# Attention inside a fused layer: q, k and v in four column groups, scores in four row groups, across as one block diagonal product

## The chip, the cores and the metric

The kernel runs on all 8 NeuronCores of one Trainium2 chip, the same program on each. A core has TensorE (PE, matmuls into PSUM), VectorE (DVE), ScalarE (ACT), GpSimd (POOL), and SyncE (SP), which issues the loads and stores. The metric is device time in microseconds of the slowest core; "us" is microseconds throughout.

## What is computed

One layer on 4 sequences of 2048 tokens with 256 channels, in float32. Attention has one head of 16 (repeated 16 times ahead of the projection), no softmax, and a causal mask that sets scores to zero. A mixture of experts follows: 2 shared and 16 routed experts, 4 chosen per token. Each half adds its input and ends in a LayerNorm.

```
qkv = ids @ qkv_w.T + qkv_b                       # 3 x 16 columns
q, k, v = split(qkv, 3)
wei = where(tril, q @ k.T, 0)
out = tile(wei @ v, 16) @ proj_w.T + proj_b
x = layernorm(x + out)
x = layernorm(x + experts(x))                     # gelu(x @ up) * gate @ down, 18 experts
```

## The kernel before

Each core has 1024 tokens of one sequence (half of it), in two tiles of 512 (p = 0, 1), each in four chunks of 128. As there is no softmax, what earlier tokens give is a 16 x 16 state, the sum of k v^T; a core with the second half of a sequence gets it from the 1024 prefix tokens (two prefix tiles of 512), the others multiply it by zero. So a chunk's output is a product *within* the chunk (masked scores times v) plus one *across* (q times the state ahead of it).

Every engine's program is written out by hand, in order, with semaphores; an instruction that waits holds up all behind it on its engine. SP issues the loads in this order: kvq (weights and biases of q, k, v), the two halves of x_t for tile 0 (x transposed, channels on partitions, 256 tokens each), two prefix tiles (into x_tok's memory), proj_rout, x_t for tile 1, then the expert weights in chunks.

The stretch that the change touches, with the lines of before:

- `warm` (L560) and `keep` (L566) are matmuls on zeros whose result nobody reads. `WARM = (9, 2, 4)`: nine run at the start, two between the two halves of tile 0's projection, four behind it.
- `front_qkv` (L579): q, k and v of a half tile, 48 columns of weights, in two blocks of 64 PSUM partitions, each block 128 tokens wide; eight products per tile, accumulated over two halves of the channels, all in one bank. An f32 product shows in the trace as two PE instructions.
- the bias is added on the way out of PSUM, one pass for each block: q by ACT `front_q` (L385), k/v by DVE `front_kv` (L933) for tile 0 and by ACT (L392) for tile 1. q_t and kv_t then hold 16 and 32 partitions by 512 tokens. q_t has a 17th row of ones; with it the state brings the bias row of the projection.
- `front_tok` (L602): four transposes give k and v with tokens on partitions; two copies (ACT for tile 0, DVE for tile 1).
- `front_scores` (L656): four products with 16 rows of contraction into one bank. DVE masks them in two passes (L955).
- `prefix_kv` (L609), in four column groups of 32 partitions; its bias pass on ACT, `prefix_tok` (L615, a transpose for each prefix tile), a copy on ACT, and `prefix_state` (L621), which sums the state with `front_ds` (L641, L644: what the chunks of the tile add).
- `front_within` (L664) and `front_across` (L671): four products each, in column groups. `residual` (L692) puts x into PSUM by transposes, `front_proj` (L700) adds the projection on top, as three products of high and low parts; o is split into them by ACT (L435) and DVE (L962).
- the first LayerNorm of tile 0: bn_stats and moments on DVE (L904), the root on POOL (L357), and the normalised x: chunks 0, 1 and 3 by ACT (`centre` L417, `scale` L423), chunk 2 by DVE (L1087).
- `front_x1t` (L712) transposes it, ACT takes it out of PSUM as x1t_hi (L441), and from there the experts run: `up` (L749) and `down` (L767).

The PSUM banks are eight tensors (m0 to m2, acc0, acc1, up_ps0 to 2) that the stages of the front share.

## Time and profile before

| what | value |
|---|---|
| median of 3 runs | 140.68 us (139.75 to 141.08) |
| the profiled execution's own time | 139.39 us |
| its span, slowest core (7) | 137.7 us; the eight cores 137.0 to 137.7 |
| busy, PE / DVE / ACT / POOL | 129.8 / 82.7 / 69.5 / 18.7 us |
| DMA | 16.80 MB, most of it in the first 27 us |

The span runs from a core's first to its last instruction; the time lies 1.7 us above it in this execution. Views of the profile give microseconds from the span's start. In a timeline a row is a group of instructions from the first start to the last end; in the chain that ended last, a row is only the part of the time in which that group was what the end waited for.

### The profile page before, as it was taken

What the parts mean: (1) busy time and instruction counts of PE and PEld (TensorE: products, weight loads), DVE (VectorE), ACT (ScalarE), POOL (GpSimd) and SP (SyncE); (2) the same over time, 40 slices, a digit from 0 to 9 for tenths busy, and PEclk for the clock granted to TensorE, in tenths of its full rate; (3) what the DMA queues carried; (4) which work ended last, traced back from release to release, by engine and by line L of the source; (5) the groups of instructions that cost most, each with busy time, mean ns of one, the idle gap of its engine ahead of it and who ended that gap; (6) DMA issues with size and microseconds to landing.
All of it is one profiled execution on the core that took longest, in us unless ns stands there. A gap on an engine that the chain in (4) does not pass through costs nothing.

```text
span 137.7 us, 2419 instructions; the slowest of 8 cores (137.0 to 137.7 us)
## 1 busy us (share of the span) xinstructions
PE 129.8 (94%) x918; PEld 113.9 (83%) x918; DVE 82.7 (60%) x203; ACT 69.5 (51%) x123; POOL 18.7 (14%) x29
## 2 busy tenths in 40 slices
PE   6999999999899999999999999999999999999920
PEld 6877776778788999888889998999889998999920
DVE  2025278898966968752955435679554544545491
ACT  4034598989946445639364543353534444353100
POOL 7000035949200000000000000022000000000040
PEclk9999999999999999999999999999999999999998
DMA  5899999500899800180001378951300000000004
GB/s 93 206 297 310 315 335 331 199 5 10 170 134 294 312 8 0 19 290 0 0 0 38 121 271 279 307 217 48 112 0 0 0 0 0 5 2 0 0 0 152
DMA packets 6363, 16.80 MB, mean 122 GB/s; under 512 B 816, under 2 KB 1840, under 8 KB 6352
## 3 DMA queue, kind: packets, MB, share of 16 engines
q1 hardware_dynamic: 6352, 16.65, 40.4%
q8 instruction: 7, 0.11, 0.3%
q14 instruction: 4, 0.03, 0.1%
HBM read 15.53 MB, written 1.11 MB: 121 GB/s over the span
## 4 chain that ended last, share of the span: by engine, by line
PE 84%; DVE 9%; ACT 2%; issue 1%; POOL 1%; DVEq 0%; POOLq 0%
PE up_ps L749 30%; PE acc L767 19%; PE m L767 17%; PE up_ps L560 4%; PE up_ps L566 2%; DVE ln_stats L904 2%; DVE x_tok L925 1%; PE m L712 1%; DVE up_lo L887 1%; PE m L579 1%; DVE pre_ln L1018 1%; POOL ln_rstd L357 1%; PE m L621 1%; ACT x1t_hi L441 1%; DVE out_tok L925 1%
## 5 line engine op out<-in xcount | busy, mean ns | idle before, releaser
L1027 DVE TENSOR_TENSOR h_lo<-h_gelu,h_hi 128x512 fp32r<-128x512 f32 x36 | 24.7, 689 | 19.5 <-ACT h_hi L473 19.3
L473 ACT ACTIVATE h_hi<-h_gelu 128x512 fp32r<-128x512 f32 x36 | 22.7, 630 | 24.6 <-DVE h_gelu L1036 16.6
L462 ACT ACTIVATE h_gelu<-up_ps 128x512 f32<-128x512 f32 x36 | 21.2, 593 | 21.0 <-PE up_ps L749 20.1
L1036 DVE TENSOR_TENSOR h_gelu<-h_gelu,gates 128x512 f32<-128x512 f32 x32 | 22.0, 689 | 14.5 <-ACT h_gelu L462 13.5
L749 PE MATMUL up_ps<-x1t_hi,up_hi 128*128 128x512 f32 x72 | 28.7, 399 | 0.0
L749 PE MATMUL up_ps<-x1t_hi,up_lo 128*128 128x512 f32 x72 | 28.4, 395 | 0.0
L749 PE MATMUL up_ps<-x1t_lo,up_hi 128*128 128x512 f32 x72 | 22.4, 392 | 0.0
L357 POOL TENSOR_TENSOR ln_rstd<-ln_var_eps,mhalf 128x2 f32<-128x2 f32 (+2 forms) x8 | 6.2, 792 | 111.8 <-DVE ln_var_eps L914 111.8
L767 PE MATMUL acc<-dn_hi,h_hi 128*128 128x256 f32 x72 | 20.4, 283 | 0.5 <-DVE x_tok L925 0.5
L767 PE MATMUL m<-dn_hi,h_lo 128*128 128x256 f32 x72 | 20.4, 283 | 0.0
L767 PE MATMUL m<-dn_lo,h_hi 128*128 128x256 f32 x72 | 20.4, 283 | 0.0
L767 PE MATMUL acc<-dn_lo,h_hi 128*128 128x256 f32 x72 | 20.4, 283 | 0.0
L767 PE MATMUL acc<-dn_hi,h_lo 128*128 128x256 f32 x72 | 20.4, 283 | 0.0
L767 PE MATMUL m<-dn_hi,h_hi 128*128 128x256 f32 x72 | 20.3, 282 | 0.0
L749 PEld LDWEIGHTS up_ps<-x1t_lo,up_hi 128*128 128x128 f32 x72 | 13.4, 188 | 3.1
L749 PEld LDWEIGHTS up_ps<-x1t_hi,up_hi 128*128 128x128 f32 x72 | 13.6, 189 | 2.1 <-POOL up_lo L351 0.2
L749 PEld LDWEIGHTS up_ps<-x1t_hi,up_lo 128*128 128x128 f32 x72 | 13.6, 189 | 1.9
L767 PEld LDWEIGHTS acc<-dn_hi,h_hi 128*128 128x128 f32 x72 | 13.7, 191 | 1.4 <-issue 0.9
L767 PEld LDWEIGHTS m<-dn_hi,h_hi 128*128 128x128 f32 x72 | 13.8, 191 | 0.7
L767 PEld LDWEIGHTS m<-dn_lo,h_hi 128*128 128x128 f32 x72 | 13.8, 191 | 0.6
L767 PEld LDWEIGHTS acc<-dn_lo,h_hi 128*128 128x128 f32 x72 | 13.7, 191 | 0.5
L767 PEld LDWEIGHTS m<-dn_hi,h_lo 128*128 128x128 f32 x72 | 13.8, 191 | 0.0
(164 smaller groups left out, 159.8 us busy)
## 6 DMA issues: line engine op xcount, KB each, us to landing
gates<-gate_dram SPq DMA_DIRECT2D x16, 512.0 KB, 9.2
gates<-up_t SPq DMA_DIRECT2D x5, 384.0 KB, 12.4
gates<-down_t SPq DMA_DIRECT2D x5, 384.0 KB, 13.0
x_t<-xt SPq DMA_DIRECT2D x4, 256.0 KB, 6.5
x_tok<-xt_prefix SPq DMA_DIRECT2D x2, 512.0 KB, 6.7
out<-out_tok SPq DMA_DIRECT2D x3, 256.0 KB, 2.6
h_gelu<-up_t SPq DMA_DIRECT2D x1, 384.0 KB, 8.9
h_gelu<-down_t SPq DMA_DIRECT2D x1, 384.0 KB, 9.4
```

The source lines that it names most:

```text
L357: pool.tensor_tensor(ln.rstd[:, a:b], ln.var_eps[:, a:b], mhalf[:, a:b], ALU.pow)\
L441: act.activation(x1t_hi[:, p, h, :], ps[:, :], ACT.Copy).then_inc(x1hi_done, 1)
L462: act.activation(h_gelu[:, (NE * t + u) % NHG, :], up_ps[u % NUP][:, :], ACT.Gelu).then_inc(gelu_done, 1)
L473: act.activation(h_hi[:, u % RING, :], h_gelu[:, g % NHG, :], ACT.Copy).then_inc(hi_done, 1)
L560: pe.matmul(ps[:, 0:P], of, of, start=True, stop=True)
L566: pe.matmul(ps[:, :], h_hi[:, RING - 1, 0:P], h_hi[:, RING - 1, :], start=True, stop=True)
L749: mm = pe.matmul(up_ps[u % NUP][:, :], w[:, u, h, :], x1t[:, t, h, :], start=n == h == 0 and w is up_hi, stop=n == 1 and h == KH - 1)
L767: mm = pe.matmul(summed_up(t, c), a[:, u % RING, tokens[c]], b[:, u, :], start=u == n == place == 0, stop=u == NE - 1 and n == 2 and last)
L904: dve.bn_stats(ln.stats[:, c, :], sums(c)).then_inc(ln.stats_done, 1)
L925: dve.tensor_scalar(dst[:, c, :], sums(c), ln.moments[:, c, 0:1], ln.rstd[:, c:c + 1], ALU.subtract, ALU.mult).then_inc(ln.done, 1)
L1027: dve.tensor_tensor(h_lo[:, u % RING, :], h_gelu[:, (NE * t + u) % NHG, :], h_hi[:, u % RING, :].bitcast(F32), ALU.subtract).then_inc(lo_d ...
L1036: dve.tensor_tensor(held, held, gates[:, r, :], ALU.mult)\
```

## The change

q is no longer computed with k and v. For each tile there are two sets of eight products, one for k and v, one for q, each in four column groups: chunk c lands in partitions 32c to 32c + 31, so kv_t and q_t become 128 x 128 with a chunk for each 32 partitions. The weights of q are padded to 32 columns with zeros, and the bias column of q holds the one that used to be written by a memset. So there is one bias pass for each of the two (q: ACT, k/v: DVE for tile 0, ACT for tile 1), and one transpose of 128 x 128 gives all tokens of k and v; the copies behind it are ACT's for both tiles.

The four score products of tile 0 run with their 16 rows at partitions 0, 32, 64 and 96, each into a bank of its own; four banks are one tensor, `quad`, so that a mask pass reads two of them. Tile 1 has two banks, and its products run in two pairs, the second of which waits for the first. The state of a chunk is written to its own 32 rows and 32 columns of a 128 x 128 block, four small writes instead of one, and across is one product for all chunks.

Around it: PE's wait for the first half of x_t is gone, it waits for both; `WARM` is ten in a row, and the fillers behind are one, two and three instead of four and six. `front_proj(0)` stands ahead of the projection of tile 1, not behind it. The first two residual transposes of tile 0 come ahead of the state sum, and the second prefix transpose behind its first half. Of the normalised chunks of tile 0 two go to ACT and two to DVE, and DVE masks tile 1 ahead of them.

```
-WARM = (9, 2, 4)
+WARM = 10
...
-        acc = [bank(f"acc{i}") for i in range(2)]
-        up_ps = [bank(f"up_ps{i}") for i in range(NUP)]
-        m0, m1, m2 = (bank(f"m{i}") for i in range(3))
+        quad = ctx.enter_context(nc.psum_tensor("quad", [P, NCH, 512], F32))
+        in_quad = [quad[:, i, :] for i in range(NCH)]
+        m0, m2 = in_quad[0], in_quad[2]
+        acc = [in_quad[1], bank("acc1")]
+        up_ps = [in_quad[3]] + [bank(f"up_ps{i}") for i in range(1, NUP)]
+        m1 = bank("m1")
...
-        BY_ACT = (0, 1, 3)
+        BY_ACT = (0, 1)
...
             def front_q(p):
-                act.wait_ge(qkv_ps, p + 1)
-                for g in range(NB):
-                    rows = slice(g * BLOCK + KV, g * BLOCK + QKV)
-                    act.activation(block_tokens(q_t[0:HS, :], g), block_rows(att[p][QKV_PS], g, KV, QKV), ACT.Identity,
-                                   bias=b_kvq[rows, :]).then_inc(q_done, 1)
+                act.wait_ge(q_ps, p + 1)
+                act.activation(q_t[:, :], att[p][Q_PS][:, 0:P], ACT.Identity, bias=b_q).then_inc(q_done, 1)
...
-                act.activation(state[0:HS, :, 0:HS], ps[:, 0:NCH, :], ACT.Copy).then_inc(state_done, 1)
+                for c in range(NCH):
+                    act.activation(state[c * QD:c * QD + HS, c, 0:HS], ps[:, c, :], ACT.Copy).then_inc(state_done, 1)
...
+            def project(p, ps, part):
                 for h in range(KH):
-                    for g in range(NB):
-                        mm = pe.matmul(att[p][QKV_PS][g * BLOCK:g * BLOCK + QKV, c * P:(c + 1) * P], w_kvq[:, h, 0:QKV],
-                                       x_block(p, h, c * NB + g), start=h == 0, stop=h == KH - 1)
+                    for c in range(NCH):
+                        mm = pe.matmul(ps[heads_at[c], 0:P], w_kvq[:, h, part * QD:(part + 1) * QD], x_block(p, h, c),
+                                       start=h == 0, stop=h == KH - 1)
                 return mm
             def front_qkv(p):
+                pe.wait_ge(xt_in[p], 32)
+                if p == 1:
+                    pe.wait_ge(wst_split, 1)
+                project(p, att[p][KV_PS], 0).then_inc(kv_ps, 1)
+                if p == 1:
+                    pe.wait_ge(state_done, NCH)
+                    pe.wait_ge(before_done, 1)
+                project(p, att[p][Q_PS], 1).then_inc(q_ps, 1)
...
-                for c in range(NCH):
-                    mm = pe.transpose(att[p][TOKENS][:, c * KV:(c + 1) * KV], kv_t[:, tokens[c]], ident[0:KV, 0:KV])
-                mm.then_inc(tok_ps, 1)
+                pe.transpose(att[p][KV_PS][:, P:2 * P], kv_t[:, :], ident[:, :]).then_inc(tok_ps, 1)
...
+                def product(ps, place, c):
+                    rows = slice(c * QD, c * QD + HS)
+                    return pe.matmul(ps[:, place * P:(place + 1) * P], kv_t[rows, :], q_t[rows, :], start=True, stop=True)
+                if p == 0:
+                    for c in range(NCH):
+                        mm = product(in_quad[c], 0, c)
+                    mm.then_inc(scores_ps, 1)
+                else:
                     pe.wait_ge(o_split, 1)
+                    for n in range(2):
+                        pe.wait_ge(scores_ps, n + 1)
+                        for i, ps in enumerate(scores1_ps):
+                            mm = product(ps, n, 2 * n + i)
+                        mm.then_inc(scores_ps, 1)
...
-                for c in range(NCH):
-                    mm = pe.matmul(att[p][OUT][heads_at[c], 0:P], state[:, c, :], q_t[:, tokens[c]], start=False, stop=True)
-                mm.then_inc(ot_ps, 1)
+                pe.matmul(att[p][OUT][:, 0:P], state[:, :, :].rearrange("p c j -> p (c j)"), q_t[:, :],
+                          start=False, stop=True).then_inc(ot_ps, 1)
```

How the order of instructions changes shows best in the programs themselves. PE at the start of the program, up to the prefix, before; up_ps, m, acc and quad are PSUM banks, v_tok and h_hi hold zeros here, and x4 means four in a row:

```order
L560 MATMUL up_ps<-v_tok 128x128 x9
L579 MATMUL m<-x_t,kvq_sb 48x128 x4
L560 MATMUL up_ps<-v_tok 128x128 x2
L579 MATMUL m<-x_t,kvq_sb 48x128 x4
L566 MATMUL up_ps<-h_hi 128x512 x4
L602 MATMUL up_ps<-ident,kv_t 128x32 x4
L656 MATMUL m<-q_t,kv_t 128x128 x4
L609 MATMUL up_ps<-x_tok,kvq_sb 32x128 x16
```

The same place now, with the lines of the changed kernel:

```order
L549 MATMUL up_ps<-v_tok 128x128 x10
L568 MATMUL acc<-x_t,kvq_sb 32x128 x8
L568 MATMUL up_ps<-x_t,kvq_sb 32x128 x8
L555 MATMUL quad<-h_hi 128x512
L586 MATMUL acc<-ident,kv_t 128x128
L639 MATMUL quad<-q_t,kv_t 128x128 x4
L592 MATMUL up_ps<-x_tok,kvq_sb 32x128 x16
```

The half-tile projection that stood between the fillers is gone; two full sets follow the ten fillers, and the four score products go to the four banks of quad.

DVE from the last moments of tile 0's LayerNorm to the state of tile 1, before:

```order
L914 TENSOR_SCALAR ln_var_eps<-ln_moments 128x2
L920 TENSOR_SCALAR neg_mean<-ln_moments 128x2
L939 COPY k_tok<-up_ps 128x64
L940 COPY v_tok<-up_ps 128x4x16
L1087 TENSOR_SCALAR x_tok<-m,ln_moments,ln_rstd 128x256
L955 TENSOR_TENSOR scores<-acc,causal 128x256 x2
L949 TENSOR_TENSOR state<-up_ps,before 16x4x16
```

And now:

```order
L907 TENSOR_SCALAR ln_var_eps<-ln_moments 128x2
L945 TENSOR_TENSOR scores<-acc,causal 128x2x128
L945 TENSOR_TENSOR scores<-up_ps,causal 128x2x128
L918 TENSOR_SCALAR x_tok<-quad,ln_moments,ln_rstd 128x256
L918 TENSOR_SCALAR x_tok<-quad,ln_moments,ln_rstd 128x256
L934 TENSOR_TENSOR state<-up_ps,before 16x16
```

The two token copies have gone to ACT, the masks stand ahead of the normalised chunks, of which there are two, and the state is written in four instructions (the last row and three more).

## Rows read from the trace of the kernel before

**Rows 1.** The page: the chain by engine, and the granted clock in 40 slices.
```profile
PEclk9999999999999999999999999999999999999998
...
PE 84%; DVE 9%; ACT 2%; issue 1%; POOL 1%; DVEq 0%; POOLq 0%
```

**Rows 2.** Chain in order of time, core 7: start us, us, engine, tile, line.
```profile
1.12 4.21 PE up_ps L560 x18
5.33 1.03 PE m L579 x8
6.36 1.07 PE up_ps L560 x4
7.43 0.57 PE m L579 x8
...
9.59 0.97 PE m L656 x8
10.56 1.01 PE up_ps L609 x32
```

**Rows 3.** Timeline of PE on core 3: start us, us, engine, line, out<-in, shapes.
```profile
5.25 0.64 PE L579 MATMUL m<-x_t,kvq_sb 128*48 128x128 f32 x8
...
9.74 1.19 PE L609 MATMUL up_ps<-x_tok,kvq_sb 128*32 128x128 f32 x32
```

**Rows 4.** Span and mean granted clock by core.
```profile
core 3: 137.0 us, clock 0.992
...
core 7: 137.7 us, clock 0.997
```

**Rows 5.** Timeline of SP, core 7: two loads in each row.
```profile
1.24 0.89 SPq L305 DMA_DIRECT2D x_t<-xt  x2
2.17 0.90 SPq L307 DMA_DIRECT2D x_tok<-xt_prefix  x2
```

**Rows 6.** Second load of each of these pairs: size, us from issue to landing.
```profile
x_t<-xt SPq DMA_DIRECT2D x1, 256.0 KB, 5.1
...
x_tok<-xt_prefix SPq DMA_DIRECT2D x1, 512.0 KB, 7.4
```

**Rows 7.** Chain in order of time, core 7, continued.
```profile
14.49 0.22 PE m L692 x2
...
14.93 0.35 PE acc L671 x8
...
15.87 1.01 PE up_ps L579 x16
...
17.44 1.59 PE up_ps L566 x6
...
21.25 0.30 PE up_ps L644 x8
...
22.09 1.09 ACT x1t_hi L441 x2
```

**Rows 8.** Timeline of PE, core 7: first and last of four projection products.
```profile
16.81 0.38 PE L700 MATMUL m<-w_hi,o_hi 32*128 32x256 f32 x1
...
16.82 0.39 PE L700 MATMUL up_ps<-w_hi,o_hi 32*128 32x256 f32 x1
```

**Rows 9.** Timeline of ACT, core 7.
```profile
8.14 0.96 ACT L385 ACTIVATE q_t<-m,kvq_sb 16x256 f32<-16x256 f32 x2 [5.84 <-PE m L579]
...
14.16 0.21 ACT L411 ACTIVATE state<-m 16x64 f32<-16x64 f32 x1 [1.25 <-PE m L621]
...
15.35 0.28 ACT L435 ACTIVATE o_hi<-acc 128x128 fp32r<-128x128 f32 x1 [0.43 <-PE acc L671]
```

**Rows 10.** Timeline of DVE, core 7.
```profile
17.49 0.43 DVE L904 BATCH_NORM_STATS2 ln_stats<-m 128x6 f32<-128x256 f32 x1 [1.54 <-PE up_ps L700]
...
20.85 0.54 DVE L1087 TENSOR_SCALAR x_tok<-m,ln_moments,ln_rstd 128x256 f32<-128x256 f32 x1 [0.56 <-POOL ln_rstd L357]
21.31 0.74 DVE L955 TENSOR_TENSOR scores<-acc,causal 128x256 f32<-128x256 f32 x2
```

More of the change, by code:

```diff
@@ L99, in build @@
         w_kvq = kvq_sb[:, 0:KH * QKV].rearrange("p (k m) -> p k m", k=KH)
-        b_kvq, b_pre, follows = (kvq_sb[:, KH * QKV + i:KH * QKV + i + 1] for i in range(3))
+        b_kv, b_q, follows = (kvq_sb[:, KH * QKV + i:KH * QKV + i + 1] for i in range(3))
         w_hi, w_lo = (sb(n, [P, C], F32R) for n in ("w_hi", "w_lo"))
         lg_t = sb("lg_t", [LG, T])
-        q_t, kv_t = sb("q_t", [HS + 1, T]), sb("kv_t", [KV, T])
+        q_t, kv_t = sb("q_t", [P, P]), sb("kv_t", [P, P])
         k_tok, v_tok = sb("k_tok", [P, NCH, HS]), sb("v_tok", [P, NT, NCH, QD])
@@ L115, in build @@
         before = sb("before", [HS, HS])
[L116 removed]
+        state = sb("state", [P, NCH, QD])
         o_hi, o_lo = (sb(n, [P, P], F32R) for n in ("o_hi", "o_lo"))
@@ L303, in _ @@
             sp.dma_start(kvq_sb[:, :], kvq).then_inc(kvq_in, 16)
-            for n, half in enumerate((xt0_in, xt_in[0])):
-                sp.dma_start(x_t[:, 0, n], xt[0, n]).then_inc(half, 16)
+            for n in range(NB):
+                sp.dma_start(x_t[:, 0, n], xt[0, n]).then_inc(xt_in[0], 16)
             for i in range(NT):
@@ L507, in _ @@
             split(0, 0)
+            front_kv(1)
             front_q(1)
-            front_kv(1)
-            centre(0)
-            centre(1)
-            scale(0)
-            scale(1)
-            centre(3)
-            scale(3)
+            front_tok(1)
+            for c in BY_ACT:
+                centre(c)
+            for c in BY_ACT:
+                scale(c)
             front_x1(0)
@@ L948, in front_state @@
                 dve.wait_ge(before_done, 1)
-                dve.tensor_tensor(state[0:HS, :, 0:HS], ps[:, 0:NCH, :],
-                                  before[:, :].unsqueeze(1).to_broadcast([HS, NCH, HS]), ALU.add).then_inc(state_done, 1)
+                for c in range(NCH):
+                    dve.tensor_tensor(state[c * QD:c * QD + HS, c, 0:HS], ps[:, c, :], before[:, :], ALU.add)\
+                        .then_inc(state_done, 1)
             def front_mask(p):
-                dve.wait_ge(scores_ps, NCH * (p + 1))
-                for a, b in PAIRS:
-                    dve.tensor_tensor(scores[:, a:b, :],
-                                      att[p][SCORES][:, a * P:b * P].rearrange("p (c t) -> p c t", c=b - a),
-                                      causal[:, :].unsqueeze(1).to_broadcast([P, b - a, P]), ALU.mult).then_inc(masked, 1)
+                dve.wait_ge(scores_ps, 2 * p + 1)
+                for n, (a, b) in enumerate(PAIRS):
+                    if p == 0:
+                        out, ps = scores[:, a:b, :], quad[:, a:b, 0:P]
+                    else:
+                        out = scores[:, n::2, :]
+                        ps = scores1_ps[n][:, 0:2 * P].rearrange("p (c t) -> p c t", c=2)
+                    dve.tensor_tensor(out, ps, causal[:, :].unsqueeze(1).to_broadcast([P, 2, P]), ALU.mult).then_inc(masked, 1)
             def front_o(p):
@@ L1068, in _ @@
             dve.memset(v_tok[:, 1], 0.0).then_inc(v_zeros, 1)
-            dve.memset(q_t[:, :], 1.0).then_inc(ones_done, 1)
             dve.wait_ge(kvq_in, 16)
-            dve.tensor_tensor(b_kept[:, :], b_pre, follows, ALU.mult).then_inc(b_kept_done, 1)
+            dve.tensor_tensor(b_kept[:, :], b_kv, follows, ALU.mult).then_inc(b_kept_done, 1)
             front_kv(0)
@@ L1080, in _ @@
             front_o(0)
-            for i in range(2):
-                front_moments(0, i)
-                negate_means(i)
-            front_tok(1)
-            dve.wait_ge(ln1.rstd_done, NCH)
-            dve.tensor_scalar(x1_tok[:, 0, 2, :], projected(0, 2), ln1.moments[:, 2, 0:1], ln1.rstd[:, 2:3],
-                              ALU.subtract, ALU.mult).then_inc(ln1.done, 1)
+            front_moments(0, 0)
+            negate_means(0)
+            front_moments(0, 1)
             front_mask(1)
+            normalise(ln1, 0, *PAIRS[1], lambda c: projected(0, c), x1_tok[:, 0])
             front_state(1)
@@ L1175 @@
         own = np.ascontiguousarray(x[seq, half * SHARE:(half + 1) * SHARE])
-        columns = np.stack([block_b, np.tile(kvq_b[:KV], NCH), np.full((P,), half)], axis=1)
+        columns = np.stack([np.tile(kvq_b[:KV], NCH), np.tile(np.concatenate([kvq_b[KV:], ones]), NCH),
+                            np.full((P,), half)], axis=1)
         in_maps.append({"xt": tiles_t(own, HALF).reshape(NT, NB, P, KH, HALF), "xt_prefix": tiles_t(x[seq, :PRE], T),
```

138 lines of the change are left out of this document (53 added, 85 removed).

## Prediction

> **What bounds it now.** I read the page first: the chain that ended last is 84% TensorE (PE) [rows 1], so the end moves by what PE's stream is shifted. The chain in order of time shows where a shift can come from: from x1t_hi at 22.09 on [rows 7], PE runs up and down products that the change touches neither in form nor in order, on any engine; ahead of it stand 22 us of start-up, attention and the first LayerNorm. So I ask one thing: how much earlier or later does x1t_hi come on the slowest core? The end follows it one for one: the router, the weight splits and the second LayerNorm hang on it in an unchanged order.
>
> Inside the 22 us the chain names PE nearly all the time, but part of that is filler: the eighteen and the four L560 and the six L566 compute nothing [rows 2, 7]. What really ends last is read from the other views. At the start it is the load of x: the second half of x_t is issued at about 1.24 + 0.45 = 1.69 and lands 5.1 later, at 6.8 [rows 5, 6]. Next are the prefix tiles: the second is issued at about 2.62 and lands 7.4 later, at 10.0 [rows 5, 6]. Core 7 is at L609 only at 10.56, just behind that landing. Core 3 comes to L609 at 9.74, and its run, 1.19 in the timeline from the first start to the last end, is longer than core 7's 1.01 in the chain: on core 3 the second tile is already about to be waited for [rows 2, 3].
>
> Why is core 3 ahead? The page's clock row reads full in every slice but the last [rows 1], yet core 7's first L579 group took 1.03 and the second 0.57 for the same eight instructions [rows 2]. So its clock was at the lower of its two levels (1.2 GHz) through the first group and rose to 2.4 GHz during the four L560 behind it. Core 3 runs even its first group in 0.64, the last instruction's latency included: it was up by 5.25 [rows 3]. On both, PE had been busy without a break since 1.12. Core 3's span is 137.0, core 7's 137.7 [rows 4]: the late clock is worth about 0.7, and the slowest core is one whose clock rises late.
>
> **The change, step by step, on core 7 with a clock that is up in time.** Ten L560, two instructions each at 4.21 / 18, end at 1.12 + 4.68 = 5.8 [rows 2]. Nothing is projected any more from the first half of x_t, and the two L560 in the middle are gone: PE stands from 5.8 until the second half is in, at 6.8 (6.85, as kvq has 131 columns in place of 99 ahead of it). k/v and q are then eight products each in four column groups; L609 is that form, 32 instructions in 1.01 [rows 2], so 0.5 for each of the two: 7.9. Before, the last group ended at 8.0, so nothing is gained yet. DVE's memset of q_t and ACT's wait for it go, the memset of state grows to 128 rows: all lie under the same load of x, and would cost nothing until that came below 3 us.
>
> Bias of q: two 16x256 passes took 0.96 together; one 128x128 pass lies between 0.28 (L435, a plain copy of that shape) and 0.48 (one of the two) [rows 9]. I take 0.36, the copy's length plus part of the difference: done at about 8.4, with the lag to ACT. The transpose of k/v, one for four, lies beside it. Scores: eight instructions in a row took 0.97 [rows 2]. In row groups the ceiling is 0.97, the floor a quarter, 0.24. I take 0.3, because four L700 products, also of 32 rows each into separate banks, begin within 0.01 of each other [rows 8]. The Trainium skill, "TensorE: Matmul & The Clock Gate", Part 3, has products in distinct 32-row groups run side by side and gives 3.07 times for four; by it, an estimate, the scores would take 0.32. Masks: 0.74 for both [rows 10], done near 9.7. The first prefix pass fits beside them.
>
> Up to here the chain is some 1.5 us shorter, but the second prefix pass cannot begin before its tile is in, at 10.05; it ends at 10.55, against 10.56 + 1.01 = 11.57 now: 1.0 left on core 7. On a core like 3 next to nothing is left, as it stands at that tile already.
>
> From there to the first bn_stats core 7 takes 17.49 - 11.57 = 5.9 [rows 2, 10]. Four terms change it. (a) The second prefix transpose now stands behind the first half of the state sum, so its copy on ACT is no longer overlapped: between 0.1 (a transpose, half of L692's 0.22) and 0.4 (with a copy of L435's shape, 0.28, behind it) [rows 7, 9]; I take 0.4, since PE has only L644 (0.30 [rows 7]) to run meanwhile and the state sum's second half waits. (b) Four state copies for one: three more, between nothing and 0.21 each [rows 9]; I take 0.1, half, as a quarter of the columns leaves mostly overhead that overlaps: +0.3. (c) Across is one product of two instructions, priced by L692's 0.22, for eight in 0.35 [rows 7]: -0.1. (d) The 1.01 of the second tile's projection leaves the place ahead of front_proj [rows 7]; the wait for the split of o that it partly covered now shows, about 0.2, with that projection and ACT's biases queued behind it: -0.8. In sum -0.2: bn_stats begin at about 16.2, 1.3 earlier than 17.49.
>
> From bn_stats to L1087 is 20.85 - 17.49 = 3.36 [rows 10], DVE and GpSimd work that stays: 19.55. One chunk moves from ACT to DVE: two normalise passes of 0.54 end at about 20.55, and the masks that now stand ahead of them (0.74) fit under GpSimd's rstd. PE from the end of the projection (16.2 + 1.01 = 17.2) runs two fillers 0.55, scores in two pairs of which the second waits for the first 0.8, outer products 0.4 (L644 and the one before it), three fillers 0.8, two pairs of transposes 0.5 each, and between them the products with v 0.4 (as L671) [rows 7]: 4.0, so 21.2, later than DVE. front_x1t now also waits for the masks, which are done by then. The halving of ACT's bias passes (four of 0.48 become two of 0.36) doesn't come out: PE's order and DVE end last. x1t_hi comes at about 21.5 in place of 22.09: **0.6 earlier on core 7, about nothing on a core like 3**.
>
> **The clock.** That holds if the clock is up. But PE's pause lies at 5.8 to 6.85, and core 7's clock rose in just about that stretch, with PE never idle before. The Trainium skill, "TensorE: Matmul & The Clock Gate", Part 1, calls the lower clock the default that sustained activity releases; by that rule a pause during warm-up puts the rise off. If a core stays at the lower level until its prefix passes, k/v and q cost 0.5 more each (1.03 against 0.57 [rows 2]) and the scores 0.3; filler and transpose lie beside ACT's bias. The two prefix passes then run from about 10.2 and 10.75, the second 0.7 later than 10.05, and x1t_hi comes at 22.2, 0.1 later than now. The time is that of the slowest of eight cores, so one such core is enough, and before already had one with a late rise.
>
> **Forecast: no measurable change.** Best case -0.4 (all eight clocks up in time: 137.7 to about 137.3, the early cores' level plus the scatter of the second tile's landing), likeliest +0.1. The profiled execution took 139.39 at a span of 137.7; the median of the three runs is 140.68, 1.3 above it. I carry the difference over: 140.68 + 0.1 = 140.8.
>
> **Rivals.**
> *Slower:* the clock of one core stays low through the state sum as well, to about 14. Each us that PE's work takes at full rate costs up to one more, the other engines' part nothing; with 0.4 to 0.6 of the three us behind 10.8 (an estimate) that is 1.1 to 1.8 on top: 141.9 to 142.6. For it: PE meets waits there in which it stands again. Against: at the lower rate its work fills them, and core 3's clock rose after less than 4.2 us of unbroken work [rows 3]. It decides once the low level lasts past 12. Chance 0.18.
> *Faster:* what I call covered comes through. If (a) and (b) cost their lower ends (-0.6) and PE's fillers end before the operands, x1t_hi follows DVE by the 0.7 that it does now (22.09 - 20.85 - 0.54): 20.55 - 0.6 + 0.7 = 20.65, 1.4 earlier, and the time is 139.3. Against: cores like 3 set the next limit at 137.0, unless their later part shrinks as well. Chance 0.14.
> *Row groups don't run side by side:* 0.7 more for the first tile, which the wait for the second prefix tile swallows (masks done at 10.4), and 0.25 for each pair in the second: 140.8 + 0.5 = 141.3. L700's rows speak against it. With the forecast and the best case (140.3) it makes up no change, chance 0.68.
>
> **Range and chances.** About 1% (1.4 us) is what a measurement of this kernel can tell from no change. The cases around the forecast run from 140.3 to 141.3; the lower ends of (a), (b) and the bias take 0.8 more off. I reach to 139.5 below and into the clock rival above, 142.3, and leave 2 in 10 outside. Faster by over 1%: 0.14; within: 0.68; slower: 0.18.
>
> **What would show it.** The two projection groups of the first tile: 0.5 each if the clock is up, 1.0 if not, core by core. A wait of PE for x_t of about 1 us from 5.8. The second prefix pass beginning at its landing (near 10.1) or later. Masks done near 9.7. First bn_stats near 16.2; x1t_hi near 21.5 on a core with an early clock and 22.2 with a late one. I am wrong if x1t_hi comes before 20.9 on the slowest core, or if groups behind 12 still take twice their time.

## The result and the profile after

The changed kernel takes 141.87 us (median of 20 runs, 141.10 to 144.17), the kernel before, run beside it, 140.93 (20 runs). The ratio is 1.010, with a 95% interval of 1.0069 to 1.0132: **about 1% slower**. The profiled execution took 141.55 at a span of 139.8 on core 3. Executions more than 1.5% above the fastest of the same kernel, or with one half of the chip over 1% longer than the other at a lower clock, are left out of the ratios.

The page, which shows core 3: the granted clock in 40 slices and the chain by engine, against [rows 1].

```profile
PEclk9965999999999999999999999999999999999996
...
PE 78%; DVE 10%; DMA 4%; ACT 3%; issue 1%; POOL 1%; SPq 1%; DVEq 0%; POOLq 0%
```

The clock row has a dent in its third and fourth slice (7 to 14 us) that [rows 1] does not have, and DMA is now in the chain. Span and mean granted clock of each core, against [rows 4]:

```profile
core 0: 137.3 us, clock 0.996
...
core 3: 139.8 us, clock 0.967
...
core 6: 137.2 us, clock 0.993
core 7: 139.6 us, clock 0.990
```

Before, the eight cores lay within 0.7 of each other. Now cores 0 and 6 are where the early cores were, cores 3 and 7 are over 2 us later, and the other four lie between (138.0 to 138.6). The timeline of PE tells why. First core 6 (start us, us, engine, line, out<-in, shapes, count, and in brackets the idle time ahead and what ended it); L549 is the filler that was L560, L568 the projection (L579), L639 the scores (L656), L592 the prefix passes (L609), L702 the transposes of x1 (L712).

```profile
1.12 4.63 PE L549 MATMUL up_ps<-v_tok 128*128 128x128 f32 x20 [1.12 <-DVE v_tok L1055]
6.68 0.65 PE L568 MATMUL acc<-x_t,kvq_sb 128*32 128x128 f32 x16 [0.92 <-DMA x_t<-xt]
7.11 0.65 PE L568 MATMUL up_ps<-x_t,kvq_sb 128*32 128x128 f32 x16
...
8.30 0.50 PE L639 MATMUL quad<-q_t,kv_t 16*128 16x128 f32 x8
...
10.00 0.65 PE L592 MATMUL up_ps<-x_tok,kvq_sb 128*32 128x128 f32 x16 [0.23 <-DMA x_tok<-xt_prefix]
...
15.61 0.39 PE L689 MATMUL quad<-w_hi,o_hi 32*128 32x256 f32 x4 [0.69 <-DVE o_lo L950]
...
20.25 0.27 PE L702 MATMUL m<-ident,x_tok 128*128 128x128 f32 x1
```

The same on core 7, whose clock was never up before the pause:

```profile
6.68 1.08 PE L568 MATMUL acc<-x_t,kvq_sb 128*32 128x128 f32 x16 [0.93 <-DMA x_t<-xt]
7.51 1.11 PE L568 MATMUL up_ps<-x_t,kvq_sb 128*32 128x128 f32 x16
...
9.49 0.81 PE L639 MATMUL quad<-q_t,kv_t 16*128 16x128 f32 x8
10.23 1.94 PE L592 MATMUL up_ps<-x_tok,kvq_sb 128*32 128x128 f32 x32
...
13.78 0.80 PE L604 MATMUL m<-kv_pre 128*16 128x80 f32 x8
...
15.21 0.73 PE L604 MATMUL m<-kv_pre 128*16 128x80 f32 x8
```

Core 1 has the same rows up to the scores, but there the clock rose at 10.12, just ahead of its prefix passes:

```profile
6.68 1.08 PE L568 MATMUL acc<-x_t,kvq_sb 128*32 128x128 f32 x16 [0.93 <-DMA x_t<-xt]
7.51 1.11 PE L568 MATMUL up_ps<-x_t,kvq_sb 128*32 128x128 f32 x16
...
10.20 1.08 PE L592 MATMUL up_ps<-x_tok,kvq_sb 128*32 128x128 f32 x32
```

And on core 3, whose clock was up by 4.4, so that its ten fillers ended at 5.15, 0.6 sooner than on core 6, and PE stood for longer:

```profile
1.12 4.03 PE L549 MATMUL up_ps<-v_tok 128*128 128x128 f32 x20 [1.12 <-DVE v_tok L1055]
7.12 0.65 PE L568 MATMUL acc<-x_t,kvq_sb 128*32 128x128 f32 x16 [1.96 <-DMA x_t<-xt]
7.55 0.92 PE L568 MATMUL up_ps<-x_t,kvq_sb 128*32 128x128 f32 x16
...
10.08 1.94 PE L592 MATMUL up_ps<-x_tok,kvq_sb 128*32 128x128 f32 x32
...
13.63 1.18 PE L604 MATMUL m<-kv_pre 128*16 128x80 f32 x8
...
15.44 0.73 PE L604 MATMUL m<-kv_pre 128*16 128x80 f32 x8
```

Its granted clock, in windows (window and its length; behind the comma the busy us of PE, of its weight loads PEld, of DVE, ACT and POOL, then the granted clock, the DMA share and GB/s):

```profile
5.00:7.00 2.00, 0.15 (x2) 0.00 (x0) 0.00 (x0) 0.00 (x0) 0.00 (x0) 1.00 0.98 298
7.00:9.00 2.00, 1.89 (x34) 1.35 (x34) 0.35 (x1) 0.37 (x1) 0.00 (x0) 0.70 1.02 327
9.00:11.00 2.00, 2.00 (x30) 1.38 (x32) 0.71 (x2) 0.34 (x2) 0.00 (x0) 0.50 0.92 268
```

0.50 is 1.2 of 2.4 GHz. Core 3 does its first projection group at full rate (0.65), the second partly at the low rate (0.92; the clock fell at 7.78), and from then on everything at the low rate, until within its first L604 (13.63). Core 7 is low from its first group on, also until within its first L604. Both pay 2.4 to 2.6 us: x1t_hi comes at 24.31 on core 3 and 24.10 on core 7, at 21.72 on core 6. Core 1, low until 10.12, has it at 22.52, and core 4, where the clock fell at 8.47 and was back at 11.88, at 23.08. Cores 2 and 5 ran at the full rate from the projection on and have it at 22.53 and 22.38: their second prefix tile was in at 10.83 and 10.67 only. Before, no core's clock fell again until the last 3 us, and x1t_hi came between 21.35 and 22.09.

Behind the prefix passes, core 6 on ScalarE (answering [rows 9]):

```profile
13.61 0.77 ACT L402 ACTIVATE state<-m 16x16 f32<-16x16 f32 x4 [0.70 <-PE m L604]
...
21.72 0.60 ACT L432 ACTIVATE x1t_hi<-m 128x512 fp32r<-128x512 f32 x1 [2.19 <-PE m L702]
```

and on VectorE ([rows 10]):

```profile
8.95 0.76 DVE L945 TENSOR_TENSOR scores<-quad,causal 128x256 f32<-128x256 f32 x2 [1.22 <-PE quad L639]
...
16.28 0.76 DVE L897 BATCH_NORM_STATS2 ln_stats<-quad 128x6 f32<-128x256 f32 x2 [0.73 <-PE quad L689]
...
19.12 0.42 DVE L945 TENSOR_TENSOR scores<-acc,causal 128x256 f32<-128x256 f32 x1 [0.36 <-PE up_ps L639]
19.46 0.41 DVE L945 TENSOR_TENSOR scores<-up_ps,causal 128x256 f32<-128x256 f32 x1
19.79 0.98 DVE L918 TENSOR_SCALAR x_tok<-quad,ln_moments,ln_rstd 128x256 f32<-128x256 f32 x2
```

So on a core whose clock stays up the first bn_stats comes 1.2 earlier than in [rows 10], but x1t_hi follows it by 5.44 (21.72 - 16.28) where it was 4.60 (22.09 - 17.49).

### The profile page after: what moved, and what is told of

The parts are those of the page before. It is cut to its first block, busy times and chain, and to the rows that moved or that the text cites. A ratio compares the mean times of both kernels' runs of the same rounds, so it can differ in the third digit from the quotient of the medians.

```text
span 139.8 us, 2434 instructions; the slowest of 8 cores (137.2 to 139.8 us)
## 1 busy us (share of the span) xinstructions
PE 128.9 (92%) x926; PEld 112.9 (81%) x926; DVE 81.9 (59%) x202; ACT 67.7 (48%) x123; POOL 18.7 (13%) x29
## 3 DMA queue, kind: packets, MB, share of 16 engines
q1 hardware_dynamic: 6352, 16.67, 40.8%
## 4 chain that ended last, share of the span: by engine, by line
PE 78%; DVE 10%; DMA 4%; ACT 3%; issue 1%; POOL 1%; SPq 1%; DVEq 0%; POOLq 0%
PE quad L757 22%; PE up_ps L739 20%; PE quad L739 10%; PE acc L757 9%; PE m L757 4%; DMA x_t<-xt 4%; DVE ln_stats L897 2%; DVE x_tok L918 1%; PE up_ps L592 1%; PE m L604 1%; DVE up_lo L880 1%; DVE pre_ln L1006 1%; PE up_ps L568 1%; POOL ln_rstd L352 1%; ACT x1t_hi L432 1%
## 5 line engine op out<-in xcount | busy, mean ns | idle before, releaser
L757 PE MATMUL quad<-dn_hi,h_hi 128*128 128x256 f32 x90 | 25.4, 282 | 0.5 <-DVE x_tok L918 0.5
L757 PE MATMUL quad<-dn_hi,h_lo 128*128 128x256 f32 x90 | 25.5, 283 | 0.0
L757 PE MATMUL quad<-dn_lo,h_hi 128*128 128x256 f32 x90 | 25.4, 283 | 0.0
L739 PE MATMUL up_ps<-x1t_hi,up_hi 128*128 128x512 f32 x48 | 19.0, 396 | 0.0
L757 PEld LDWEIGHTS quad<-dn_hi,h_hi 128*128 128x128 f32 x90 | 17.1, 190 | 2.0 <-issue 0.9
L757 PEld LDWEIGHTS quad<-dn_lo,h_hi 128*128 128x128 f32 x90 | 17.1, 191 | 1.1
L757 PEld LDWEIGHTS quad<-dn_hi,h_lo 128*128 128x128 f32 x90 | 17.2, 191 | 0.0
L757 PE MATMUL acc<-dn_hi,h_hi 128*128 128x256 f32 x36 | 10.2, 283 | 0.0
L757 PE MATMUL acc<-dn_lo,h_hi 128*128 128x256 f32 x36 | 10.2, 283 | 0.0
L757 PE MATMUL acc<-dn_hi,h_lo 128*128 128x256 f32 x36 | 10.2, 283 | 0.0
## 6 DMA issues: line engine op xcount, KB each, us to landing
h_gelu<-down_t SPq DMA_DIRECT2D x1, 384.0 KB, 10.2
```

The costliest lines, as they stand in the source:

```text
L739: mm = pe.matmul(up_ps[u % NUP][:, :], w[:, u, h, :], x1t[:, t, h, :], start=n == h == 0 and w is up_hi, stop=n == 1 and h == KH - 1)
L757: mm = pe.matmul(summed_up(t, c), a[:, u % RING, tokens[c]], b[:, u, :], start=u == n == place == 0, stop=u == NE - 1 and n == 2 and last)
```

## The experiments

Three theories stood against each other. **Pause** (theory 1 or A in the expectations): the change leaves PE idle ahead of the first projection, since nothing is projected from the first half of x_t any more and the fillers between the halves are gone; that pause keeps or pulls the clock down. **Order** (2 or B): the changed order behind the prefix passes is longer by itself. **Filler** (3 or C): filler only delays what is behind it. D, E and F came later and concern cores with an early clock.

Beside the times, one number tells the theories apart: the share of core spans over 138.4, called late here (of the kernel before, 19 in 20 spans lie at or below it). The first four runs were on a chip whose cores 4 to 7 were about 2 us longer with the kernel before as well (median span 139.2, cores 0 to 3 137.3), so there only cores 0 to 3 are counted, no ratio is given, and the times, which cores 4 to 7 set, decide nothing. (In the profile of e1 cores 4 to 7 ran at a granted clock of 0.81 from about 35 to 45 us, and from x1t_hi to the end they took 117.2 to 117.5, where cores 0 to 3 took 115.6 to 115.8.) As a span can be late for such a reason too, x1t_hi is the surer sign where there is a trace.

| run | what it is | median us, beside before | ratio (95%) | late | median span |
|---|---|---|---|---|---|
| | the change | 141.87, 140.93 | 1.010 (1.0069 to 1.0132) | 0.51 of 160 | 138.5 |
| e11 | the change, beside e9 and e10 | 141.44, 139.81 | 1.0126 (1.0075 to 1.0177) | 0.27 of 48 | 137.75 |
| e1 | 13 fillers | 142.29, 141.34 | | 0.12 of 32 | 137.5 |
| e2 | 17 fillers | 142.20, 141.34 | | 0.03 of 32 | 137.75 |
| e3 | before, with a pause | 143.37, 141.34 | | 0.54 of 24 | 138.75 |
| e4 | no filler ahead of x1t | 142.25, 141.34 | | 0.50 of 24 | 138.4 |
| e5 | 13 fillers, one between prefix passes | 141.20, 139.72 | 1.0059 (1.0012 to 1.0106) | 0.17 of 96 | 137.8 |
| e6 | 6 fillers | 142.54, 139.72 | 1.0176 (1.0097 to 1.0254) | 0.84 of 32 | 139.45 |
| e7 | half tile projected on landing | 140.15, 139.72 | 1.0024 (0.9985 to 1.0064) | 0.08 of 96 | 137.7 |
| e8 | e5, q projection moved | 140.09, 139.72 | 1.0018 (0.9973 to 1.0063) | 0.07 of 96 | 137.7 |
| e9 | e8, chunk 3 on ScalarE | 139.97, 139.81 | 1.0018 (0.9981 to 1.0055) | 0.03 of 88 | 137.5 |
| e10 | e9 with e7's start | 140.00, 139.81 | 0.9989 (0.9956 to 1.0023) | 0.06 of 96 | 137.6 |
| e12 | e10, no filler ahead of x1t | 140.72, 139.59 | 1.0056 (1.0011 to 1.0102) | 0.19 of 96 | 137.8 |
| e13 | e12, masks turned round | 140.56, 139.49 | 1.0049 (1.0007 to 1.0092) | 0.10 of 72 | 137.5 |
| | before, beside e1 to e4 | 141.34 | | 0.09 of 44 | 137.3 |
| | before, beside e5 to e8 | 139.72 | | 0.05 of 232 | 137.4 |
| | before, beside e9 to e11 | 139.81 | | 0.05 of 184 | 137.4 |
| | before, beside e12 | 139.59 | | 0.04 of 136 | 137.3 |
| | before, beside e13 | 139.49 | | 0.04 of 112 | 137.3 |

**e1 and e2: more filler.**

```diff
-WARM = 10
+WARM = 13        (e2: 17)
```

> The changed kernel with 13 products on zeros at the start instead of 10; nothing else. They end 1.3 us later at the lower clock, so PE's pause ahead of the first projection shrinks from 0.9 to 2 us to at most about 1. Theory 1 (the pause keeps or pulls the clock down, and this is what made the change slower): fewer cores with a late or fallen clock, slowest span 138 to 138.8 in place of 139.8, time about 0.5% above to 0.5% below the kernel before. Theory 2 (the changed order behind the prefix is what is longer): nothing changes, 1% slower than before. Theory 3 (the filler delays the projection): slower still by up to 0.5 us.

> The changed kernel with 17 products on zeros at the start. At the lower clock they last to about 8.4, at the full one to about 6.5 to 7, so hardly any pause is left. Theory 1: every core's clock rises once, by 8, and stays up; spans 137.0 to 137.7, time 0.5 to 1% below the kernel before. Theory 2: as the changed kernel, 1% slower. Theory 3: projection up to 1.2 us later on cores with a late clock, of which 0.7 is hidden by the wait for the second prefix tile.

With thirteen the late share of cores 0 to 3 falls from 0.6 (the change's own cores 0 to 3) to 0.12, near the 0.09 of before. In the profile of e1 all eight clocks rise once, by 6.8, none falls in the first 34 us, and x1t_hi comes at 21.4 to 22.2 on every core. With seventeen 0.03 are late; what is not late is 0.25 later (137.75 for 137.5), which is what the filler theory has right. On one core of e2's profile (core 6) the clock fell all the same, behind a pause elsewhere: PE stood from 9.26 to 10.63 for the second prefix tile, and the clock fell at 10.98.

**e3: the pause put into the kernel before.** It waits for both halves of x_t ahead of the first product and leaves out the fillers between the halves.

```diff
                     pe.wait_ge(xt0_in, 16)
+                    pe.wait_ge(xt_in[p], 16)
                     project(p, 0)
-                    warm(WARM[1], up_ps[2], v_tok[:, 0].rearrange("p c j -> p (c j)"))
-                    pe.wait_ge(xt_in[p], 16)
```

> The kernel before with one thing of the change: the first half of tile 0 is projected only when the second half is in, and the two products on zeros between the halves are gone; so PE stands from 5.3 to the landing at 6.2 to 7.3. Theory 1: clocks fall or rise late on one or more cores, slowest span 139 to 140, 1 to 1.5% slower than before. Theories 2 and 3: at most 0.6 us slower, the projection of the first half (0.5 to 1.0) now being behind the landing, partly hidden by the wait for the prefix.

With this one edit the kernel before is late about as often as the changed one (0.54 of cores 0 to 3, against 0.60), and the median span of these cores is 138.75, against 137.3 without it. Its core 0, PE:

```profile
1.12 4.21 PE L560 MATMUL up_ps<-v_tok 128*128 128x128 f32 x18 [1.12 <-DVE v_tok L1066]
6.33 1.95 PE L579 MATMUL m<-x_t,kvq_sb 128*48 128x128 f32 x16 [0.99 <-DMA x_t<-xt]
```

The pause is 0.99, and sixteen products behind it take 1.95, where core 3's first eight in [rows 3] took 0.64. x1t_hi comes at 23.1. The eight cores of this profile part by their clock: where it rose only at 9.9 to 10.6 (cores 0, 1, 3 and 5) x1t_hi comes at 23.0 to 23.7; where it was up by 5.9 and still was at x1t_hi (cores 2, 4 and 7), at 21.5 to 22.1, as in the kernel before; and on core 6, whose prefix tiles were waited for until 11.38 and 12.64 and whose clock fell at 12.23, at 26.39. None of the change's products, passes or orders is in this kernel, so the order theory can't account for it.

**e4: the filler ahead of x1t taken out of the changed kernel.**

```diff
             pe.wait_ge(q_done, 2)
-            keep(3, m1)
             front_x1t(0, (0, 1))
```

> The changed kernel without the three products on zeros ahead of the first transposes of the normalised x (0.8 us of PE). Theory 1: the loss is ahead of the prefix, so this gains 0.3 us at most (until the normalised chunks are what is waited for): still 0.7 to 1% slower than before. Theory 2 (PE's order behind the prefix is the loss): 0.6 to 0.8 us back.

Of the 0.6 to 0.8 that the order theory expected, 0.1 is won: x1t_hi follows bn_stats by 5.33 to 5.36 on the six cores whose clock was up by 7 and stayed. Its share of late spans settles nothing, as cores 0 and 1 of its profile ran at a granted clock of 0.81 from about 41 to 56 us and took 1.8 longer from x1t_hi to the end than core 2 (117.3, 115.5). On its core 5 the transposes of x1, without filler ahead of them, start hardly earlier against bn_stats (20.06 behind 16.20, 3.86) than on core 6 of the change (20.25 behind 16.28, 3.97), and PE idles for 0.64 instead; what it waits for comes back in e12. On its core 3 the clock fell at 20.56, behind such a wait (19.82 to 20.43).

**e5: thirteen fillers and one more between the prefix passes.**

```diff
-WARM = 10
+WARM = 13
...
             prefix_kv(0)
+            keep(1, m1)
             prefix_kv(1)
```

> The changed kernel with thirteen fillers ahead of the first projection in place of ten, and one more 512-column filler between the two prefix passes. Theory A (PE's pauses ahead of the scores keep the clock low or pull it down): with thirteen alone one core in eight of cores 0 to 3 still had a span over 138.4; here at most one in twenty, and in the trace every core's clock rises once, by 7, and does not fall before the end; spans of cores 0 to 3 about 137.5. Theory B (the changed order behind the prefix passes is longer by itself): spans stay at 138 and more on cores whose clock rose early. Theory C (filler only delays the work behind it): x1t_hi later by the filler's 0.3 on every core, 21.9 to 22.4, and spans 137.8.

In the profile it is as the pause theory had it: eight clocks that rise by 6.7 and stay up, spans of 137.3 to 138.1. Over twelve executions 0.17 are late (0.10 of cores 0 to 3), more than the one in twenty expected: a miss in size. And the median span is 0.4 above that of before, which filler does not cure.

**e6: less filler.**

```diff
-WARM = 10
+WARM = 6
```

> The changed kernel with six fillers in place of ten: PE's pause ahead of the first projection is longer by four fillers, 4 x 0.47 = 1.9 at the lower clock, so about 3 us in all. Theory A: nearly every core comes out of the pause at the lower clock and stays there into the state sum or beyond; more than 0.8 of the core spans lie over 138.4 (0.6 with ten), several at 139.5 and more; time about 143. Theory B: nothing changes against ten fillers, as no work is added or delayed: 141.9. Theory C: the same or a little earlier.

0.84 of the spans are late, and the ratio rises to 1.0176. Nothing is added here and eight filler instructions fewer stand ahead of the projection than in the change, for which the filler theory expected the same time or a gain. PE on core 2:

```profile
6.56 0.64 PE L568 MATMUL acc<-x_t,kvq_sb 128*32 128x128 f32 x16 [2.51 <-DMA x_t<-xt]
...
13.22 1.25 PE L604 MATMUL m<-kv_pre 128*16 128x80 f32 x8
```

Its clock was up at 4.4, fell at 7.8 behind the pause of 2.51, and was back at 14.6. Cores 3 and 4 did the same within 0.3.

**e7: one part of the change undone.** The changed kernel, but the first two chunks are projected when the first half of x_t lands, with nine fillers ahead and two between the halves, as before.

```diff
-WARM = 10
+WARM = (9, 2)
...
+                if p == 0:
+                    pe.wait_ge(xt0_in, 16)
+                    project(p, att[p][KV_PS], 0, (0, 1))
+                    project(p, att[p][Q_PS], 1, (0, 1))
+                    warm(WARM[1], up_ps[2], v_tok[:, 0].rearrange("p c j -> p (c j)"))
+                    pe.wait_ge(xt_in[p], 16)
+                    project(p, att[p][KV_PS], 0, (2, 3)).then_inc(kv_ps, 1)
+                    project(p, att[p][Q_PS], 1, (2, 3)).then_inc(q_ps, 1)
+                    return
```

> The changed kernel with one part undone: the first two chunks are projected as soon as the first half of x_t has landed, with two fillers between the halves, as in the kernel before (nine fillers ahead); all the rest is the change's. Theory A: the stretch from 5.3 to 7 has work in it again, so fewer cores come late: about 0.2 of the spans of cores 0 to 3 over 138.4, median 137.6, and the time within 0.3 of the kernel before; what is left comes from the wait ahead of the second prefix pass. Theory B: cores late as in the changed kernel, 0.6 of them. Theory C: as B, since the filler count is nearly the same.

With only this undone the loss is gone, as far as a measurement can tell: 1.0024 (0.9985 to 1.0064), 0.08 late. PE on core 0 runs through the stretch in which the change stood:

```profile
5.26 1.07 PE L569 MATMUL acc<-x_t,kvq_sb 128*32 128x128 f32 x8
6.12 0.74 PE L569 MATMUL up_ps<-x_t,kvq_sb 128*32 128x128 f32 x8
6.79 0.71 PE L550 MATMUL up_ps<-v_tok 128*128 128x128 f32 x4
7.43 0.63 PE L569 MATMUL acc<-x_t,kvq_sb 128*32 128x128 f32 x8
```

**e8: the q projection of the second tile moved into PE's wait for o_lo.** On top of e5; its bias goes ahead of that of k and v on ScalarE.

```diff
...
             front_across(0)
+            front_q(1)
             front_proj(0)
-            front_qkv(1)
+            front_kv(1)
```

> As with the filler between the prefix passes (thirteen ahead, one between), and the second tile's q projection moved ahead of front_proj, into PE's wait for the low part of o (0.69 in the trace of the changed kernel), its bias ahead of that of k and v on ScalarE. If the wait really was idle time on the path, the scores of the second tile start 0.5 earlier (17.6 for 18.2), masks are off VectorE before rstd is there, and x1t_hi comes 0.3 to 0.5 earlier than without the move: 21.2 to 21.6; spans of cores 0 to 3 about 137.1, at or below those of the kernel before. If VectorE's chain from bn_stats to the normalised rows ends last anyway, x1t_hi stays as it is (21.6 to 22) and spans are about 137.5.

The second case came out. x1t_hi still follows bn_stats by 5.43 on core 3 (21.55 - 16.12), since the wait only moved: the transpose of k and v now waits for its bias. PE, core 3:

```profile
14.69 0.65 PE L568 MATMUL m<-x_t,kvq_sb 128*32 128x128 f32 x16
15.45 0.39 PE L696 MATMUL quad<-w_hi,o_hi 32*128 32x256 f32 x4
...
17.14 0.33 PE L593 MATMUL up_ps<-ident,kv_t 128*128 128x128 f32 x1 [0.49 <-ACT kv_t L383]
```

The 0.69 is not seen any more, and 0.49 stands behind it. That e8 is nearer to before than e5 lies in fewer late spans (0.07 for 0.17); what of that is the edit and what scatter, these runs do not tell.

**e9, e10, e11: chunk 3 back on ScalarE, one filler for three ahead of x1t; the same with e7's start; the change again.**

```diff
-        BY_ACT = (0, 1)
+        BY_ACT = (0, 1, 3)
...
-            keep(3, m1)
+            keep(1, m1)
...
+            negate_means(1)
...
-            normalise(ln1, 0, *PAIRS[1], lambda c: projected(0, c), x1_tok[:, 0])
+            normalise(ln1, 0, 2, 3, lambda c: projected(0, c), x1_tok[:, 0])
```

> As with the q projection moved (thirteen fillers ahead, one between the prefix passes), and two more things put back behind the first bn_stats: ScalarE centres and scales chunk 3 again, so VectorE normalises one chunk and not two, and one filler in place of three stands ahead of x1t. Theory D (behind the first bn_stats the change made the chain longer, 5.4 to x1t_hi where the kernel before takes 4.6, because VectorE normalises two chunks behind the masks and fillers and the product with v stand ahead of the transposes): x1t_hi follows bn_stats by 4.9 to 5.0, so 21.1 to 21.9, spans of cores with an early clock 136.8 to 137.4, and the time is 0.3 below the kernel before. Against it: if PE's own order ends last, 5.3 to 5.4 stays and so do spans of 137.7. If fillers there held the clock up, some core's clock falls between 18 and 21.

> The same as the kernel with chunk 3 back on ScalarE and the q projection moved, but with the first half of x_t projected as it lands, nine fillers ahead and two between, in place of thirteen ahead. Theory A: both ways of filling the stretch from 5 to 7 keep the clock, so at most 0.1 of the spans lie over 138.4 in either; the time is that of the run with thirteen fillers within 0.2. If work on the operands themselves is worth more than filler, it is 0.3 below it.

> The changed kernel as it is, on the chip of the two runs beside it. Theory A: half of the core spans over 138.4 (0.51 in the first measurement), time 1.0% above the kernel before; the two kernels beside it, which hold its edits of projections, bias passes, transposes, scores and across, lie 1.0 to 1.4 below it.

e9 and e10 can't be told from the kernel before or from each other; e10 is the lowest of all (0.9989, 0.9956 to 1.0023), so no version here is measurably faster than the kernel before. The execution of e9 that was profiled took 430.69 us, with every part stretched, and is left out. In e10 x1t_hi follows bn_stats by 5.19 on core 7 (21.63 - 16.44): 0.25 of the 0.84 is back, half of what theory D expected. On core 3 of the same profile PE still stood for 0.84 ahead of the first half, the clock rose at 10.49, and x1t_hi came at 24.29: the start of e7 makes a late clock rarer, but does not rule it out. e11 has the loss again: 1.0126, with fewer late spans than expected (0.27), but at least one in each of its six executions, and the slowest core sets the time. It also shows a fall behind another wait, on core 7:

```profile
8.33 0.64 PE L592 MATMUL up_ps<-x_tok,kvq_sb 128*32 128x128 f32 x16
10.22 0.65 PE L592 MATMUL up_ps<-x_tok,kvq_sb 128*32 128x128 f32 x16 [1.25 <-DMA x_tok<-xt_prefix]
...
11.27 1.06 PE L681 MATMUL quad<-ident,x_t 128*128 128x128 f32 x4
```

The four L681 take 1.06 here and 0.60 at full rate: the clock fell at 11.08, and this was the slowest core, 138.8.

**e12: e10 without the filler ahead of x1t.**

```diff
-            keep(1, m1)
             front_x1t(0, (0, 1))
```

> The kernel with the first half of x_t projected as it lands, the q projection moved and chunk 3 back on ScalarE, now without the filler ahead of x1t. Theory E (what is left against the kernel before is PE's order behind bn_stats: filler, the first transposes, the products with v and the last transposes follow each other without a wait, the first transposes at 20.1 though their rows are there at 19.7): x1t_hi follows bn_stats by 4.75 in place of 5.2, spans of cores with an early clock 136.9 to 137.5, time 139.4 to 139.6, 0.2 to 0.4 below the kernel before. Against it: VectorE's and ScalarE's rows end last, and 5.1 to 5.2 stays. If the filler held the clock, some core's clock falls behind 19.

x1t_hi did not come earlier but later (5.37 behind bn_stats), and the timeline of PE on core 7 names the reason:

```profile
20.25 0.30 PE L717 MATMUL m<-ident,x_tok 128*128 128x128 f32 x1 [0.64 <-DVE scores L961]
```

The transposes wait for the masks, which the filler had hidden: one of x1t's banks holds the second tile's scores until they are masked. And PE starts them 0.29 behind the end of the masks (19.96 and 20.25), where on core 7 of e10, with the filler running, it was 0.10 (20.03 and 20.13). More spans are late than in e10 (0.19 for 0.06).

**e13: the two masks turned round,** so that x1t's bank is read first and PE waits for three in place of four.

```diff
-                    pe.wait_ge(masked, 4)
+                    pe.wait_ge(masked, 3)
...
-                for n, (a, b) in enumerate(PAIRS):
+                for n in ((1, 0) if p else (0, 1)):
+                    a, b = PAIRS[n]
```

> The kernel of the run before (no filler ahead of x1t), with VectorE's two mask passes of the second tile in the other order, so that the bank which x1t needs is read first, and PE waiting for three masks in place of four. Theory F (what a core with an early clock still loses against the kernel before is the new wait of x1t's first transposes for the masks: 0.64 of idle PE with the filler gone, hidden under filler with it): the first transposes start at the end of the first mask pass, 0.4 earlier, x1t_hi follows bn_stats by about 4.95 in place of 5.37, and PE's pause there is 0.2 and not 0.6; spans of cores with an early clock 136.9 to 137.6, fewer than 0.1 of the spans over 138.4 (0.19 in the run before), time 139.4 to 139.7. Against it: if the rows of chunk 3 on ScalarE or VectorE's normalised rows end last, the first transposes move and x1t_hi does not; and if the late cores of the run before came from something other than that pause, 0.19 stays.

```profile
20.19 0.30 PE L717 MATMUL m<-ident,x_tok 128*128 128x128 f32 x1 [0.28 <-DVE scores L962]
```

x1t_hi follows bn_stats by 5.01 on core 7 (21.68 - 16.67), as theory F had it (4.95), and the median span falls from 137.8 to 137.5. So the wait for the masks is worth 0.36 in this order of work, and against the change's 5.44, 0.43 of the 0.84 is back; the other half was not taken apart. The time is not as expected: three of nine executions lie at 139.3 to 139.5, with all spans between 137.1 and 137.8, level with the best of before; the other six have one late core or two, at 138.5 to 139.0. Which of the remaining waits makes those late was not profiled and stays open.

## Why the prediction was wrong

The time lies inside the range (139.5 to 142.3), but the change made the kernel measurably slower, where no measurable change was forecast.

**What bounds it: right.** The end follows x1t_hi one for one: span less x1t_hi is 115.5 on cores 3, 6 and 7 of after (139.8 - 24.31, 137.2 - 21.72, 139.6 - 24.10), 115.6 on core 7 of before.

**The step by step with an early clock: right in its sum.** Core 6, with its clock up by 5.71, has the projection groups 0.43 apart (0.5 said), masks done at 9.71 (9.7), the second prefix pass at its tile's landing, 10.00 (10.05), bn_stats at 16.28 (16.2), x1t_hi at 21.72 (21.5). Three sizes were off. The scores take 0.50 in the timeline, where the old form took 1.13 there (L656, either tile, core 3 of before): side by side, but 0.3 was too little. By the factor of 3.07 that the Trainium skill, "TensorE: Matmul & The Clock Gate", Part 3, gives for four row groups, an estimate, it would be 0.37; the timeline has a factor of 2.3. Term (b), four state copies: 0.77 in all, 0.51 said. Term (d), the wait for the split of o: 0.69, 0.2 said. The sum from the second prefix pass to bn_stats was 6.28, where the prediction had 6.15: the rest of the stretch was shorter than said, and was not taken apart. The end of DVE's two normalise passes was added up 0.1 too low (19.55 and twice 0.54 is 20.63, not 20.55; core 6 has 20.77), which changes nothing in a sum that goes by PE.

**"front_x1t now also waits for the masks, which are done by then": right, but by the filler alone.** On core 6 the masks end at 19.87 and the first transpose starts at 20.25, behind the three fillers. With these gone PE stands for 0.64 (e4, core 5), so the wait is real, and taking out the filler could not give back what the sum counts for it.

**The wait of PE for x_t: right on six cores, too short on two.** Said: 1 us from 5.8. It was between 0.8 and 1.4 on six cores, but 1.96 on core 3 and 1.88 on core 4: an early clock ends the fillers sooner, at 5.15 and 5.48, and these cores' x_t landed at 7.1 and 7.4.

**The second prefix tile: right on some cores.** Said: in at 10.05. It was waited for until 9.97 and 10.00 on cores 0 and 6, but until 10.83 and 10.67 on cores 2 and 5, and with a full clock these ended at 138.0 and 138.1.

**The step that failed is the clock.** The prediction had the pause and the stretch in which it lies. The Trainium skill, "TensorE: Matmul & The Clock Gate", Part 1, has the lower clock as the default that activity releases, and the prediction took from it that a pause puts the rise off; the traces agree on cores 1 and 7, where the clock rose at 10.12 and 13.98, and not on cores 0 and 5, where it rose at 6.5, while PE still stood.

The prediction ended the low level at the prefix passes, 10.2 to 10.75, and so priced it at 0.1. Core 1 is that case: its passes begin at 10.20, and x1t_hi comes at 22.52 where 22.2 was said. But on cores 3 and 7 the low level lasted into the state sum, to about 14 (L604 in their rows), and x1t_hi came at 24.1 to 24.3. That was the slower rival, which "decides once the low level lasts past 12", and it had only 0.18. Its price, 1.1 to 1.8 beyond 22.2, was a little low: 1.9 to 2.1.

The two arguments held against it were no good. One was that at the lower rate PE's work fills the waits: it did (core 7 has no wait between 6.68 and 14), and the clock stayed low all the same. The other was that core 3 of before had risen after less than 4.2 us of unbroken work [rows 3]: on core 1 of the change the clock did rise ahead of the prefix passes, at 10.12, on core 7, with the same rows up to the scores, only at 13.98. What parts the two cores stays open. And that a clock which is already up can fall again was in no case at all; cores 3 and 4 were lost that way.

That the slowest core alone sets the time holds: each of the change's twenty executions had at least one late span. In the medians the loss is smaller (0.94) than the 2.6 between cores 3 and 6 of the profile: the kernel before, run beside the change, lay at 140.93 and not at the 139.39 of its profiled execution. The spans of those executions are not on record, so what held them up is not shown.

**Row groups as serial work: refuted,** by the 0.50 above.

## What to carry to other kernels

Ahead of any change that gives TensorE less to do early in a program, list the waits that it leaves open there, core by core, and price a late or a fallen clock to the end of the stretch in which the rate matters, not to the next landmark: one late core of eight sets the time. Work on operands that arrive in parts can be worth more as a bridge than it costs in instructions: here the same 32 instructions issued in two halves, with two fillers between (e7), gave back nearly all of the 1%. And a filler can hide a real wait: take it out once, to see whether something stands behind it, before the order is put down as what ends last.

## What was not expected of the hardware

The clock of a core fell from 2.4 to 1.2 GHz after single pauses of PE of 1.37 (e2, core 6), 1.96 (the change, core 3) and 2.51 us (e6, core 2), on core 7 of e11 after two, of 1.03 and 1.25, and on core 3 of e4 behind a last one of 0.61; each time only when PE was at work again. Pauses of the same size did not always bring a fall: core 0 of e1 stood for 1.25 and core 2 of e3 for 1.78 ahead of the first projection, and both stayed at full rate. Nor did a pause always hold back the rise: on cores 0 and 5 of the change it came at 6.5, inside their pauses (5.76 to 6.56 and 5.75 to 7.18). Once down, the clock could stay down under work: on core 3 of the change from 7.78 to 14.61, with PE busy for all of the 4 us from 9 to 13. What decides, core by core, between a fall and none is not shown by these runs.
